# A selective state-space layer with a linear layer behind it: one Softplus per tile, and the residual sum of three batches on GpSimd

## The chip, the cores and the metric

One core of one Trainium2 chip. The metric is the device time of one execution in microseconds (us), here as the median of several runs. The kernel works in fp32 throughout.

## What is computed

For each of four batches, with `x` of 512 tokens x 512 channels and a context of 512 tokens x 256 channels:

```
xp    = in_proj(context)                       # 256 -> 512 channels
u     = silu(causal_conv4(xp) + conv_b)
dt, B, C = x_proj(u)                           # 16 + 16 + 16 rows
delta = softplus(dt_proj(dt) + dt_b)
state[t] = state[t-1] * exp(delta * A) + (delta * u) * B[t]    # 16 states per channel
y     = (sum over states of state * C + D * u) * silu(layernorm(x))
x1    = x + y
out   = x1 + layernorm(x1) @ sum(factors) / sqrt(8) + ffn_bias
```

## The kernel before, in words

Channels lie on the partitions in the scan: a batch is 4 channel tiles (e) of 128 x 512 tokens, times 16 states (n). A **unit** is one tile and one state, so that a batch has 64 units and the kernel 256 (k = 64 b + 4 n + e; the last batch takes its last four states tile by tile). A unit goes through all engines:

- ScalarE (ACT), L486: `decay = exp(delta * A)`. For each state it also makes four 128 x 512 tiles of `delta * u * B` with the tokens on the partitions (L516, "row").
- TensorE (PE), L728: four transposes bring that product into one of two PSUM tiles `dbu`.
- VectorE (DVE), L609: the scan `state = decay * state + dbu`.
- GpSimd (POOL), L427: `prod = state * c_row`, with C broadcast over the partitions by a DMA through DRAM.
- PE, L749: four transposing matmuls add `prod` into the sum `acc[e]` of its tile. They run four units behind (LAG).

The queues between them are short: 8 decays ahead of the scan (L485), 2 `dbu`, 5 states (L608), 8 products (L426).

Everything else is a **stage** (kinds such as `conv`, `usilu`, `dt`, `zstat`, `gate`, `x1`, `ffn`), and each engine's instruction stream is written out by hand: the tables PE_AT, ACT_AT, DVE_AT and POOL_AT (lines 24 to 85) give, for each batch, behind which unit of that engine each stage is issued; -12 is 12 units before the batch begins, in the batch ahead, and 71 lies 7 units into the next one. BANKS (lines 87 to 96) says which of the two spare PSUM banks each stage of PE takes; a bank comes free by the semaphore that `emptied` (L321) names. An engine executes in order, so a stage that waits holds back all behind it.

Of the stages these matter here:

- **Softplus.** PE `dt` (L790) leaves the projection in PSUM. DVE L645 adds the bias and caps at 30 into `work`; ACT L558 and L560 take exp and ln(1 + .); DVE L653 takes the larger of that and the uncapped value, and this is `delta`. Each of the 16 tiles thus takes four instructions on two engines. POOL `du` (L443) then makes `delta * u`, PE transposes it (L799), ACT copies it to `du_t` (L563), from which the rows are made. In batch 0 the first state goes without the rows, by `bu` (DVE, L650) and `direct` (POOL, L440).
- **The end of a batch.** ACT `zsilu` (L541) makes the gate from x, whose layernorm statistics come from DVE `zstat` (L629, L633); PE transposes it (L804), DVE `zcopy` copies it to `zs`. DVE `gate` (L663) multiplies `acc[e]` by it in PSUM, DVE `x1` (L667) adds that to x in `xin`. PE may start the next batch's sums in `acc[e]` only once `x1` has read it (L737). Then come the statistics (L675), the transposes of x1 (L816), their copies (L569), POOL's sum with the bias row (L450), the linear layer (L823) and its combination (L691), and the store.
- **Activation tables.** Silu lies in one table set, Exp and Ln in another. `preload_act_table_set` after the last `usilu` (L527) writes the way back; loads without a line of their own are put in ahead of the first function that needs them (L541). A batch's `zsilu` and the next batch's `usilu` stand together, so that one Silu load serves both; in all 11 loads run.

The queue of SyncE (SP) carries the DMAs in a fixed order: per batch the context of a later one, C of the next batch (store, then four broadcasts, each after the products that still read its place), the four stores of the output, then x of the batch after next (L398), which waits for those stores because it takes their buffer.

Of the kernel before, what the change touches and what calls it, by code (L numbers as in the profile page):

```python
# [10 lines left out]
P = 128  # L11
LN_EXP = "natural_log_exp_and_others"
SILU = "silu_and_others"
LN_EPS = 1e-5
SOFTPLUS_LINEAR = 30.0
# [26 lines left out]
ACT_AT = [
    dict(far=(-16, -14, -12), conv=(-15, -13, -11, -9), usilu=(-10, -8, -7, -6), xproj=(-5,), dt=(-4, -3, -1, 0),
         bt=(-2,), dut=(0.01, 1, 3, 4),
         row=(None, 5, 5.01, 5.02, 9, 14, 17, 21, 25, 29, 32.02, 41.04, 41.06, 44, 50, 53), zrstd=(5.03,),
         zsilu=(41, 41.01, 41.02, 41.03), x1t=(66.03, 69, 72, 79.01), rstd=(79,)),
    dict(conv=(-63.98, -32, -31.99, -26), usilu=(-22.95, -22.93, -22.92, -22.91), zrstd=(-19.99,), xproj=(-12,),
         dt=(-10.99, -10.98, -6.99, -3), bt=(-7,), dut=(-2.99, -1, -0.99, 1),
         row=(2, 2.01, 2.02, 3, 11, 18, 22, 25, 29, 33, 37.01, 39.08, 42, 50.01, 54.01, 56.01),
         zsilu=(39, 39.01, 39.02, 39.03), x1t=(67.03, 73, 75, 76.01), rstd=(92,)),  # L50
    dict(conv=(-47, -30, -27, -26.98), usilu=(-24.96, -24.95, -24.94, -24.93), xproj=(-14,), bt=(-13.98,),
         dt=(-10, -8, -6, -1), dut=(-0.99, 0, 0.01, 2),
         row=(3, 3.01, 3.02, 4, 14, 17.01, 21, 25, 29, 33, 37, 41, 44, 50.01, 50.05, 52.01), zrstd=(49,),
         zsilu=(50, 50.02, 50.03, 50.04), x1t=(66, 68, 70, 76), rstd=(101,)),
    dict(conv=(-52, -47, -19, -17), usilu=(-13.94, -13.93, -13.92, -13.91), xproj=(-12,), bt=(-11.98,),
         zrstd=(-11.97,), dt=(-11, -10.99, -6, -5.99), dut=(-4, -2, -1.99, -1),
         row=(0, 0.01, 0.02, 3, 12.01, 17, 21, 26, 29, 33, 38, 41, 41.01, 41.02, 41.03, 45),
         zsilu=(63, 63.01, 63.02, 63.03), x1t=(63.04, 63.05, 63.06, 63.07), rstd=(63.08,)),
]
DVE_AT = [  # L60
    dict(tap=(-22, -21, -20, -19, -18, -17, -16, -15, -14), dt=(-13, -12, -11, -7), soft=(-10, -8, -6, -2),
         bu=(-9, -5, -4, -3), zstat=(2, 2.01, 2.02, 2.03), zshift=(5,), zcopy=(36.01, 37, 37.01, 64),
         gate=(64.01, 67, 67.02, 70), x1=(64.02, 67.01, 67.03, 70.01), stats=(71, 71.01, 71.02, 71.03),
         wmean=(71.04, 71.05, 71.06, 71.07), ffn=(90, 92, 97.01, 119.01)),
    dict(tap=(-65, -64, -63, -33, -32, -31.99, -31.98, -31, -30, -29.99, -29, -28),
         zstat=(-23, -22.99, -22.98, -22.97), dt=(-13, -12.99, -10.99, -8.99), zshift=(-12.98,),
         soft=(-12, -11, -9, -7), zcopy=(40, 67, 67.01, 67.06), gate=(64, 67.02, 67.04, 68),
         x1=(64.01, 67.03, 67.05, 68.01), stats=(74.01, 82, 82.01, 82.02), ffn=(86, 102, 103, 106.02)),
    dict(tap=(-54, -53, -52, -35.99, -35, -34.99, -34.98, -34, -33, -32.99, -32, -31), dt=(-18, -15, -12, -9),
         soft=(-16, -13, -10, -8), zstat=(9, 9.01, 9.02, 22.01), zshift=(42,), zcopy=(44, 50.04, 67, 67.03),  # L70
# [803 lines left out]
```

## Time and profile before

| | us |
|---|---|
| median of 3 runs (466.6 to 469.16) | 467.08 |
| the profiled execution's own time | 467.27 |
| its span, first to last instruction | 465.4 |
| mean granted TensorE clock, share of full speed | 0.982 |

The span is 1.87 us shorter than the time of its own execution. Busy time is the union of an engine's instructions. What a stage is worth has to be read from the stretch in which it lies, since the engines take turns in being the fullest.

### The profile page before, as it was taken

To read this page: it belongs to the slowest core of one execution; us is meant where nothing else is said; L and a number is where in the kernel's file an instruction comes from. 1 tells how busy PE (TensorE), PEld (TensorE's weight loads), DVE (VectorE), ACT (ScalarE), POOL (GpSimd) and SP (SyncE) were. 2 spreads that over 40 slices of the span, in tenths; PEclk is the share of its full clock that TensorE was granted. 3 is DMA by queue.
4 is the path that set the end of the run, shared out by engine and by line. 5 is a ranking of instruction groups with operands and counts; after the bars stand their busy time and mean duration, and the time that the engine had idled before them with its cause. 6 is when DMAs were issued, how large, how long until landed. Compare 5 with 4: busy or idle time off the path is not lost.

```text
span 465.4 us, 7620 instructions
## 1 busy us (share of the span) xinstructions
PE 428.9 (92%) x2640; PEld 305.8 (66%) x2640; DVE 421.8 (91%) x487; ACT 406.1 (87%) x659; POOL 378.9 (81%) x307
## 2 busy tenths in 40 slices
PE   8896987879989999999999999999998999999997
PEld 3245766656777776676677766766576877777852
DVE  3589999999999998987999999999999999989982
ACT  4679999999899789999999878989999999999520
POOL 0379899879997599786996597997598799999961
PEclk9959999999999999999999999999989999999999
DMA  8785350551952001000057000012332000000012
GB/s 285 154 335 151 71 92 8 128 92 56 294 95 104 0 2 45 4 23 0 1 193 330 1 2 24 0 46 113 126 149 92 2 0 1 24 24 1 0 47 90
DMA packets 13494, 37.30 MB, mean 80 GB/s; under 512 B 1600, under 2 KB 1728, under 8 KB 11408
## 3 DMA queue, kind: packets, MB, share of 16 engines
q1 hardware_dynamic: 9184, 28.84, 16.5%
q0 software_dynamic: 3696, 7.34, 9.5%
q10 hardware_dynamic: 576, 0.64, 0.4%
q8 instruction: 21, 0.34, 0.3%
q14 instruction: 17, 0.14, 0.1%
HBM read 32.49 MB, written 4.33 MB: 79 GB/s over the span
## 4 chain that ended last, share of the span: by engine, by line
ACT 38%; PE 37%; DVE 8%; issue 5%; POOL 2%; DVEq 0%; ACTq 0%; POOLq 0%
ACT bx_t L516 17%; ACT decay L486 14%; PE dbu L728 12%; PE acc L749 9%; DVE state L609 5%; PE spare L823 5%; PE spare L767 2%; PE acc L823 2%; PE spare L790 2%; POOL prod L427 1%; PE spare L816 1%; PE acc L739 1%; ACT u L525 1%; ACT zs L541 1%; PE spare L775 1%
## 5 line engine op out<-in xcount | busy, mean ns | idle before, releaser
L427 POOL TENSOR_TENSOR prod<-state,c_row 128x512 f32<-128x512 f32 x256 | 323.7, 1358 | 45.7 <-DVE state L609 43.4
L609 DVE TENSOR_TENSOR_SCAN state<-decay,dbu 128x512 f32<-128x512 f32 x252 | 290.8, 1203 | 15.1 <-ACT decay L486 8.1
L486 ACT ACTIVATE decay<-delta,a_neg 128x512 f32<-128x512 f32 x256 | 168.7, 718 | 13.9 <-DVE state L609 13.7
L728 PE MATMUL dbu<-ident,bx_t 128*128 128x128 f32 x976 | 154.9, 282 | 16.1 <-DVE state L609 9.5
L749 PE MATMUL acc<-ident,prod 128*128 128x128 f32 x1024 | 156.7, 276 | 4.3 <-POOL prod L427 2.6
L516 ACT ACTIVATE bx_t<-du_t,bt 128x512 f32<-128x512 f32 x244 | 155.3, 715 | 1.1 <-PE dbu L728 0.8
L728 PEld LDWEIGHTS dbu<-ident,bx_t 128*128 128x128 f32 x976 | 109.3, 142 | 63.9 <-DVE state L609 33.3
L749 PEld LDWEIGHTS acc<-ident,prod 128*128 128x128 f32 x1024 | 120.1, 142 | 17.9 <-POOL prod L427 12.6
L823 PE MATMUL spare<-w_ffn,h_t 128*128 128x512 f32 x104 | 49.8, 595 | 0.6 <-DVE work L623 0.6
L443 POOL TENSOR_TENSOR work<-delta,u 128x512 f32<-128x512 f32 x16 | 21.3, 1341 | 7.9 <-DVE delta L653 7.9
L623 DVE SCALAR_TENSOR_TENSOR work<-spare,chan,work 128x511 f32<-128x511 f32 (+2 forms) x36 | 25.9, 730 | 0.4 <-ACT work L495 0.3
L767 PE MATMUL spare<-ctx_t,w_in 128*128 128x512 f32 x48 | 25.1, 647 | 1.3 <-DVE work L623 1.0
L823 PEld LDWEIGHTS spare<-w_ffn,h_t 128*128 128x128 f32 x104 | 17.6, 190 | 12.4 <-issue 11.5
L569 ACT COPY h_t<-spare 128x512 f32<-128x512 f32 x16 | 9.3, 582 | 13.1 <-PE spare L816 13.1
L450 POOL TENSOR_TENSOR xin<-xin,bias_row 128x512 f32<-128x512 f32 x12 | 15.1, 1277 | 5.3 <-PE spare L816 5.0
L775 PE MATMUL spare<-u,w_xp 128*48 128x512 f32 x32 | 15.5, 601 | 2.3 <-ACT u L525 2.2
L739 PE MATMUL acc<-d_diag,u 128*128 128x128 f32 x128 | 16.9, 275 | 0.0
L691 DVE SCALAR_TENSOR_TENSOR xin<-spare,xrs,xin 128x512 f32<-128x512 f32 x13 | 9.6, 740 | 7.2 <-PE spare L823 6.5
L739 PEld LDWEIGHTS acc<-d_diag,u 128*128 128x128 f32 x128 | 15.6, 192 | 0.5 <-issue 0.5
L767 PEld LDWEIGHTS spare<-ctx_t,w_in 128*128 128x128 f32 x48 | 8.8, 206 | 9.5 <-issue 6.6
L558 ACT ACTIVATE work<-work 128x512 f32<-128x512 f32 x16 | 10.0, 624 | 4.2 <-DVE work L645 4.2
L790 PE MATMUL spare<-xdbl,w_dt 16*128 16x512 f32 x24 | 12.9, 630 | 0.6 <-ACT xdbl L551 0.3
(86 smaller groups left out, 335.3 us busy)
## 6 DMA issues: line engine op xcount, KB each, us to landing
c_row<-c_scratch SPq DMA_DIRECT2D x16, 1024.0 KB, 6.7
w_ffn<-factors POOLq DMA_DIRECT2D x7, 1024.0 KB, 8.9
xin<-x SPq DMA_DIRECT2D x4, 1024.0 KB, 6.3
out<-xin SPq DMA_DIRECT2D x16, 256.0 KB, 2.0
ctx_t<-ctxT SPq DMA_DIRECT2D x3, 512.0 KB, 4.6
w_ffn<-factors SPq DMA_DIRECT2D x1, 1024.0 KB, 9.4
ctx_t<-ctxT ACTq DMA_DIRECT2D x2, 256.0 KB, 4.6
w_in<-winT SPq DMA_DIRECT2D x2, 256.0 KB, 4.2
```

The costliest lines, as they stand in the source:

```text
L427: nc.gpsimd.tensor_tensor(prod[:, k % SPR], state[:, k % SST], c_row[:, n], ALU.mult).then_inc(multiplied, 1)
L443: nc.gpsimd.tensor_tensor(work[:, j], delta[:, b % 2, j], u[:, j], ALU.mult).then_inc(du_ready, 1)
L486: nc.scalar.activation(decay[:, k % SDA], delta[:, b % 2, e], ACT.Exp, scale=a_neg[:, e, n:n + 1]).then_inc(decay_ready, 1)
L516: nc.scalar.activation(row_tiles(b, j)[:, t], du_t[:, b % 2, t], ACT.Copy, scale=bt[:, b % 2, t, DR + j:DR + j + 1]).then_inc(bx_ready, 1)
L609: nc.vector.tensor_tensor_scan(state[:, k % SST], decay[:, k % SDA], bu[:, k] if k < ET else dbu[k % SDBU][:], 0.0, ALU.mult, ALU.add).the ...
L623: nc.vector.scalar_tensor_tensor(out=work[:, e, s:], in0=bank_of["conv", b, e][:, :L - s], scalar=taps[:, e, DC - 1 - s:DC - s], in1=work[ ...
L728: last = nc.tensor.transpose(dbu[k % SDBU][:, t * P:(t + 1) * P], row[:, t, e * P:(e + 1) * P], ident[:])
L739: last = nc.tensor.matmul(acc[e][:, t * P:(t + 1) * P], u[:, e, t * P:(t + 1) * P], d_diag[:, e], start=(t == 0), stop=False, skip_group_c ...
L749: last = nc.tensor.matmul(acc[e][:, t * P:(t + 1) * P], prod[:, k % SPR, t * P:(t + 1) * P], ident[:], start=False, stop=(n == NS - 1), is ...
L767: last = nc.tensor.matmul(bank[:], w_in[:, c, i * P:(i + 1) * P], ctx_t[:, c], start=(c == 0), stop=(c == KT - 1))
L790: nc.tensor.matmul(bank[:], w_dt[:, j * P:(j + 1) * P], xdbl[0:DR, :], start=True, stop=True).then_inc(dt_done, 1)
L823: last = nc.tensor.matmul(bank[:], h_t[:, i, c], w_ffn[:, c], start=(c == 0), stop=(c == ET - 1))
```

## The change

- ACT `dt` reads the projection from PSUM and makes `delta` with one ACTIVATE Softplus, with the bias in it. DVE's `dt` and `soft`, ACT's Exp and Ln and three semaphores go. Softplus has a table set of its own: in batch 0 it is loaded after `usilu` in place of the Exp and Ln set, in the others ahead of the first `dt`, and the Exp and Ln set is loaded after the last `dt` of every batch.
- In batches 0 to 2 `gate` writes its product to `zs` in SBUF rather than into `acc[e]`, and `x1` becomes a stage of POOL, which adds `zs` to `xin`. In the last batch both stay on DVE as they were.
- PE starts the next sums once `gate` has run, rather than `x1`.
- All placement tables and banks are written anew.

The core of the diff; of the tables the lines of stages that the prediction speaks of:

```diff
+SOFTPLUS = "softplus"
-SOFTPLUS_LINEAR = 30.0
...
                     if j == ET - 1:
-                        nc.scalar.preload_act_table_set(LN_EXP)
+                        nc.scalar.preload_act_table_set(LN_EXP if b else SOFTPLUS)
...
                 elif kind == "dt":
-                    act.wait_ge(dt_capped, k + 1)
-                    nc.scalar.activation(work[:, j], work[:, j], ACT.Exp).then_inc(dt_exp, 1)
-                    act.wait_ge(dt_exp, k + 1)
-                    nc.scalar.activation(work[:, j], work[:, j], ACT.Ln, bias=1.0).then_inc(dt_ln, 1)
+                    act.wait_ge(dt_done, k + 1)
+                    nc.scalar.activation(delta[:, b % 2, j], bank_of[kind, b, j][:], ACT.Softplus,
+                                         bias=b_dt[:, j:j + 1]).then_inc(delta_ready, 1)
+                    if j == ET - 1:
+                        nc.scalar.preload_act_table_set(LN_EXP)
...
-                elif kind == "dt":
-                    dve.wait_ge(dt_done, k + 1)
-                    nc.vector.tensor_scalar(work[:, j], bank_of[kind, b, j][:], b_dt[:, j:j + 1], SOFTPLUS_LINEAR,
-                                            ALU.add, ALU.min).then_inc(dt_capped, 1)
...
-                elif kind == "soft":
-                    dve.wait_ge(dt_ln, k + 1)
-                    nc.vector.scalar_tensor_tensor(out=delta[:, b % 2, j], in0=bank_of["dt", b, j][:],
-                                                   scalar=b_dt[:, j:j + 1], in1=work[:, j], op0=ALU.add,
-                                                   op1=ALU.max).then_inc(delta_ready, 1)
...
-                    nc.vector.tensor_tensor(acc[j][:], acc[j][:], zs[:, j], ALU.mult).then_inc(y_gated, 1)
+                    nc.vector.tensor_tensor(acc[j][:] if b == END else zs[:, j], acc[j][:], zs[:, j],
+                                            ALU.mult).then_inc(y_gated, 1)
...
+                elif kind == "x1":
+                    pool.wait_ge(y_gated, k + 1)
+                    tile = xin[:, b % 2, :, j * P:(j + 1) * P]
+                    nc.gpsimd.tensor_tensor(tile, zs[:, j].rearrange("p (t c) -> p t c", c=P), tile, ALU.add).then_inc(
+                        x1_added, 1)
...
-                    pe.wait_ge(x1_ready, ET * (b - 1) + e + 1)
+                    pe.wait_ge(y_gated, ET * (b - 1) + e + 1)
```

The new places of some stages, by engine and batch (before -> after):

| stage | batch 0 | batch 1 | batch 2 | batch 3 |
|---|---|---|---|---|
| ACT `dt` | -4 to 0 -> -9 to -6 | -11 to -3 -> -1 | -10 to -1 -> -34 | -11 to -6 -> -1 |
| POOL `du` | -8 to -3 -> -8 to -3 | -12 to -8 -> -7 | -16 to -8 -> -39 | -11 to -8 -> -9 |
| ACT `xproj` | -5 -> -10 | -12 -> -12 | -14 -> -45 | -12 -> -2 |
| DVE `zstat` | 2 -> -16 to -13 | -23 -> -46 | 9 to 22 -> -8 | -14 -> -9 |
| `x1` | DVE 64 to 70 -> POOL 67 | DVE 64 to 68 -> POOL 66 to 69 | DVE 64 to 68 -> POOL 62 to 74 | DVE, unchanged |
| last `ffn` on DVE | 119 -> 111 | 106 -> 114 | 127 -> 127 | at the end |

In batch 0 a negative place orders the head only, in which no unit runs: DVE's `zstat` now stands between the second and the third of its nine `tap` instructions (L623), where before it stood behind unit 2.

## Rows read from the trace of the kernel before

**Rows 1.** The page's first part: busy us, share of the span, instructions

```profile
PE 428.9 (92%) x2640; PEld 305.8 (66%) x2640; DVE 421.8 (91%) x487; ACT 406.1 (87%) x659; POOL 378.9 (81%) x307
```

**Rows 2.** Busy us of each engine by stretch, then clock and DMA share

```profile
core 0: us, PE busy (x) PEld busy (x) DVE busy (x) ACT busy (x) POOL busy (x), PEclk, DMA share, GB/s
46.00:103.00 57.00, 47.81 (x340) 36.45 (x339) 55.75 (x59) 56.74 (x90) 50.80 (x42) 1.00 0.42 79
103.00:138.00 35.00, 32.03 (x213) 24.38 (x212) 33.36 (x35) 33.72 (x60) 33.69 (x28) 0.95 0.57 143
138.00:157.00 19.00, 18.82 (x128) 14.64 (x127) 18.76 (x27) 16.62 (x29) 11.70 (x10) 1.00 0.28 82
157.00:247.00 90.00, 86.20 (x541) 61.26 (x539) 81.80 (x85) 85.39 (x137) 78.88 (x65) 1.00 0.13 47
247.00:356.00 109.00, 104.18 (x663) 76.41 (x662) 106.56 (x127) 98.81 (x162) 89.69 (x73) 0.98 0.19 74
356.00:443.00 87.00, 82.05 (x597) 65.83 (x596) 82.75 (x86) 79.83 (x129) 81.23 (x66) 1.00 0.05 19
```

**Rows 3.** The page's chain that ended last, by engine

```profile
ACT 38%; PE 37%; DVE 8%; issue 5%; POOL 2%; DVEq 0%; ACTq 0%; POOLq 0%
```

**Rows 4.** Groups by line, what the change takes out: busy, mean ns | idle before

```profile
L645 DVE TENSOR_SCALAR work<-spare,chan 128x512 f32<-128x512 f32 x12 | 8.9, 741 | 0.5 <-PE spare L790 0.2
...
L653 DVE SCALAR_TENSOR_TENSOR delta<-spare,chan,work 128x512 f32<-128x512 f32 x12 | 8.7, 731 | 0.0
...
L558 ACT ACTIVATE work<-work 128x512 f32<-128x512 f32 x16 | 10.0, 624 | 4.2 <-DVE work L645 4.2
...
L560 ACT ACTIVATE work<-work 128x512 f32<-128x512 f32 x16 | 10.1, 632 | 0.5
```

**Rows 5.** Groups by line, the nearest to what it adds, and du

```profile
L525 ACT ACTIVATE u<-work,chan 128x512 f32<-128x512 f32 x16 | 10.6, 712 | 1.3 <-POOL work L435 1.0 <-DVE work L623 0.3
...
L527 ACT ACT_TABLE_LOAD x4 | 5.1, 1283 | 0.1
...
L667 DVE TENSOR_TENSOR xin<-acc,xin 128x512 f32<-128x512 f32 x16 | 11.1, 692 | 0.5
...
L450 POOL TENSOR_TENSOR xin<-xin,bias_row 128x512 f32<-128x512 f32 x12 | 15.1, 1277 | 5.3 <-PE spare L816 5.0 <-DVE xmv L684 0.2
...
L443 POOL TENSOR_TENSOR work<-delta,u 128x512 f32<-128x512 f32 x16 | 21.3, 1341 | 7.9 <-DVE delta L653 7.9
```

**Rows 6.** The timeline of ACT around a table load: start, us, instruction

```profile
96.11 1.93 ACT L525 ACTIVATE u<-work,chan 128x512 f32<-128x512 f32 x3
98.07 1.28 ACT L527 ACT_TABLE_LOAD   x1
99.36 1.95 ACT L486 ACTIVATE decay<-delta,a_neg 128x512 f32<-128x512 f32 x3
```

**Rows 7.** The timeline of the head, four engines

```profile
20.35 3.02 PE L790 MATMUL acc<-xdbl,w_dt 16*128 16x512 f32 x6 [0.76 <-ACT xdbl L551]
...
24.07 0.74 DVE L653 SCALAR_TENSOR_TENSOR delta<-acc,chan,work 128x512 f32<-128x512 f32 x1
...
24.91 1.27 POOL L443 TENSOR_TENSOR work<-delta,u 128x512 f32<-128x512 f32 x1 [7.88 <-DVE delta L653]
...
37.05 7.46 ACT L516 ACTIVATE bx_t<-du_t,bt 128x512 f32<-128x512 f32 x12
...
37.93 4.68 POOL L427 TENSOR_TENSOR prod<-state,c_row 128x512 f32<-128x512 f32 x3
...
38.97 0.66 DVE L629 BATCH_NORM_STATS2 zst<-xin 128x6 f32<-128x512 f32 x1
...
42.14 1.55 DVE L609 TENSOR_TENSOR_SCAN state<-decay,h_t 128x512 f32<-128x512 f32 x1
```

**Rows 8.** DMA issues: KB each, median us from issue to landing

```profile
xin<-x SPq DMA_DIRECT2D x4, 1024.0 KB, 6.3
out<-xin SPq DMA_DIRECT2D x16, 256.0 KB, 2.0
```

More of the change, by code:

```diff
@@ L41 @@
 ]
 ACT_AT = [
[L43 to L58, printed above, removed]
+    dict(far=(-21, -18, -17), conv=(-20, -19, -16, -14), usilu=(-15, -13, -12, -11), xproj=(-10,),
+         dt=(-9, -8, -7, -6), bt=(-5,), dut=(-4, -3, -1, 3),
+         row=(None, 4, 4.01, 4.02, 8, 12, 16, 19, 28, 32, 34.01, 39, 43, 49, 49.06, 52), zrstd=(17,),
+         zsilu=(49.01, 49.02, 49.03, 49.04), x1t=(76, 76.02, 76.03, 77), rstd=(78,)),
@@ L59 @@
+    dict(conv=(-63.95, -11, -10, -9.98), usilu=(-7.96, -7.95, -7.93, -7.92), xproj=(-2,),
+         dt=(-1, -0.99, -0.98, -0.97), dut=(-0.96, -0.95, -0.93, -0.92), zrstd=(-0.94,), bt=(0,),
+         row=(1, 1.01, 1.02, 3, 11, 16, 17.01, 25, 29, 32, 38, 42, 42.01, 42.02, 43, 45),
+         zsilu=(63, 63.01, 63.02, 63.03), x1t=(63.04, 63.05, 63.06, 63.08), rstd=(63.07,)),
 ]
 DVE_AT = [
[L61 to L70, printed above, removed]
-         gate=(64, 64.02, 67.01, 68), x1=(64.01, 64.03, 67.02, 68.01), stats=(69, 82, 82.01, 93),
-         ffn=(94, 101, 127.02, 127.05)),
@@ L73 @@
-    dict(tap=(-59, -58, -57, -54.97, -54, -53.98, -24, -23.99, -23.98, -23.97, -23, -21.99),
-         zstat=(-14, -13.99, -13.98, -13.97), dt=(-12, -11.98, -10, -9.99), zshift=(-11.99,),
-         soft=(-11, -10.99, -9, -8), zcopy=(59, 60, 61, 62), gate=(63, 63.03, 63.06, 63.08),
-         x1=(63.01, 63.04, 63.07, 63.09), part=(63.1, 63.11, 63.12, 63.13), stats=(63.14, 63.15, 63.16, 63.17),
-         ffn=(63.18, 63.19, 63.2, 63.21)),
+    dict(tap=(-18, -17, -12, -11, -10, -9, -8, -7, -6), zstat=(-16, -15, -14, -13), bu=(-5, -4, -3, -2), zshift=(17,),
+         zcopy=(45, 45.01, 45.02, 47), gate=(64, 64.01, 65, 66.01), stats=(70.01, 70.02, 70.03, 70.04),
+         wmean=(72.01, 72.02, 72.03, 72.04), ffn=(86, 93, 99, 111)),
@@ new lines @@
+    dict(tap=(-65, -64, -63, -34, -28, -24, -23.99, -23, -22, -21.99, -21, -20), zstat=(-46, -45.99, -45.98, -45.97),
+         zshift=(8,), zcopy=(65, 66.01, 67.01, 68.01), gate=(66, 67, 68, 69), stats=(71, 71.01, 71.02, 72),
+         ffn=(97, 108, 109, 114.01)),
+    dict(tap=(-62, -61.98, -61.97, -61.96, -61, -60, -59.99, -59, -58, -55, -54, -53),
+         zstat=(-8, -7.99, -7.98, -7.97), zshift=(-7,), zcopy=(51, 51.01, 52, 52.01), gate=(64, 64.01, 65, 66),
+         stats=(79, 79.01, 79.02, 79.03), ffn=(80, 94, 102, 127.04)),
@@ L78 @@
+    dict(tap=(-66, -65, -46, -18, -17.99, -17.98, -17.97, -17, -16, -15.99, -15, -14),
+         zstat=(-9, -8.99, -8.98, -8.97), zshift=(-5,), zcopy=(58, 59, 60, 61), gate=(63, 63.02, 63.05, 63.07),
+         x1=(63.01, 63.03, 63.06, 63.09), part=(63.08, 63.1, 63.11, 63.12), stats=(63.13, 63.14, 63.15, 63.16),
+         ffn=(63.17, 63.18, 63.19, 63.2)),
 ]
 POOL_AT = [
-    dict(tap=(-12, -11, -10), factor=(None, -9, 2, 15, 28, 38, 50, 59), du=(-8, -6, -4, -3), direct=(-7, -5, -2, -1),
-         bias=(71, 90, 90.01, 95)),
```

82 lines of the change are left out of this document (46 added, 36 removed).

## The prediction, made before the changed kernel was run

> **What bounds the kernel now.** I read the busy shares of the page first. PE is at 92% of the span, DVE at 91%, ACT at 87%, POOL at 81% [rows 1]: no engine has much room, and an average over stages can't say which one limits. The busy times by stretch do (the number behind the times is the stretch's length, then come PE, its weight loads, DVE, ACT, POOL) [rows 2]. From 46 to 103 us, in batch 0, ACT is busy 56.74 of 57 us: it is the bound, with DVE close behind at 55.75. From 103 to 138 ACT, POOL and DVE all stand at 33.4 to 33.7 of 35. At the entry to batch 1, 138 to 157, PE (18.82) and DVE (18.76) both fill 19 us. From 157 to 247 PE leads with 86.2 of 90, and DVE has room (81.8). From 247 to 356 DVE leads with 106.56 of 109, PE has 104.18. From 356 to 443 DVE (82.75), PE (82.05) and POOL (81.23) are near each other in 87. The chain of waits says the same from another side: ACT 38%, PE 37%, DVE only 8% of the span [rows 3]. So the reader is to see that DVE is full without being the one that most of the chain runs through.
>
> **The change, part by part.** DVE loses both its Softplus instructions. Twelve of the sixteen tiles stand in the rows at 741 and 731 ns [rows 4]; the four of batch 0 take as long, so 16 x (0.741 + 0.731) = 23.6 us. It loses twelve residual sums of 692 ns [rows 5], 8.3 us. DVE goes from 421.8 to some 390 us.
>
> ACT loses Exp and Ln, 10.0 + 10.1 = 20.1 us [rows 4]. It gains 16 Softplus. No such operation is in the trace; its shape, bias operand and engine are those of the Silu at L525, 10.6 us for sixteen [rows 5], and that is what I take. The range's ends are the Exp alone, 10.0 us, and the whole pair that it replaces, 20.1 us [rows 4]. It also gains table loads: one more in batch 0 (there the Softplus load takes the place of one that was there) and two in each of batches 1 to 3, seven in all. A load is 1283 ns [rows 5], and the timeline shows nothing lost around it: the third Silu ends at 98.04, the load runs from 98.07, the next Exp starts at 99.36 [rows 6]. So +9.0 us, and ACT's sum is -20.1 + 10.6 + 9.0 = -0.5 us: **ACT stays as full as it is**. Its 4.2 us of waiting for DVE ahead of the Exp [rows 4] go, most of them in the head.
>
> A rule of the Trainium skill speaks against this part. "ScalarE: Activation LUTs", section "What ACT_TABLE_LOAD costs", has each switch as the load of about 1283 ns and a drain of about 1380 ns, 2.66 us together, and its rules advise grouping functions by table set, which a set of its own for Softplus works against. By that page seven loads would be 18.6 us and ACT's sum +9.1 us. The trace agrees on the load and shows no drain beside it.
>
> POOL gains twelve sums of two SBUF operands, for which L450 (1277 ns) is the same form [rows 5]: +15.3 us, to 394 us. Each is 1.8 times what it cost on DVE. PE's work stays; it only gets `acc[e]` one DVE instruction, 0.69 us, earlier for the next batch.
>
> The sum over engines is then PE 429, ACT 406, POOL 394, DVE 390, against 429, 406, 379, 422. The fullest engine is not relieved; what can be gained is the time in which PE stood idle because of DVE.
>
> *Head.* Before, PE starts the projections at 20.35, the first `delta` is written from 24.07 to 24.81, and POOL starts on it at 24.91 [rows 7]. With one ACTIVATE behind the first matmul, cap, Exp, Ln and maximum (0.74 + 0.62 + 0.63 + 0.73 = 2.7 us) become 0.7, and bt's and other work no longer lies between; I take -2.6 for the pieces on the path, waits included. Against that, `zstat` (four pairs of instructions, from 38.97 to 42.14 = 3.2 us [rows 7]) moves into the chain of taps, on which everything in the head hangs: +3.2. Its x was issued early; if it were late, taps would wait (0 to 2 us more). So the first `delta` comes some 0.5 us later than before. But all four now come 0.7 us apart, so POOL's eight instructions before the first product run back to back, 8 x 1.28 = 10.2 us where they took 13.0 (24.91 to 37.93), and the 3.2 us of `zstat` no longer hold up the fourth scan at 42.14. The head ends near 25.4 + 10.2 = 35.6 instead of 37.93: **-2.3 us**, which ACT's rows (from 37.05, twelve in one piece [rows 7]) inherit, and from them the stretch in which ACT is the bound.
>
> *Batch 0* from 46 to 103 us: ACT is at 99.5%, its work unchanged: 0. From 103 to 138 DVE loses 8 x 0.74 = 5.9 us, but ACT and POOL at 96% stay: -1. *Entry to batch 1*: PE at 99%: 0; POOL gets four sums and all four bias sums here, 5.1 + 3.8 us more in a stretch in which it was busy 11.7 of 19, so it is covered; without that cover it would cost up to 1.6 us (8.9 less the 7.3 free). *157 to 247*: PE is the bound, DVE had room: -1. *247 to 356*: DVE at 97.8% falls by some 8.7 us (a batch's Softplus, 5.9, and its four sums, 2.8); PE is next at 104.18. If PE fills 98% rather than 95.6%, 106.3: -2.7. *356 to 443*: PE at the same 98% would give 83.7, but POOL's 81.23 hold it, with up to four sums more, so I take -2.
>
> *Waits that the change adds.* `du` on POOL now stands 7 and 9 units ahead of batches 1 and 3, while the Softplus it needs stands behind the last decay of the batch before. ACT can be at most 8 decays ahead of the scan. In batch 3 `du` follows product 183 and the Softplus follows decay 191, which may start when scan 183 has ended: decay 0.7, load 1.28, Softplus 0.7 make 2.7 us, of which product 183 covers 1.3. POOL waits 1.4 us, with products, PE's transposes of `du` and, behind them in PE's queue, the next `dbu` waiting too: **+1.5**. In batch 1 the place leaves two units more: 0 if ACT is that far ahead. In batch 2 all of it is made 30 units early. Before, `du` waited for `delta` only once, 7.9 us in the head [rows 5]. The other new place is `zstat` of batch 3, five units behind the last `ffn` of batch 1: store 2.0 and load 6.3 us [rows 8] with their issue make about 9 us, five units at the mean pace (405 us / 256 = 1.58) 7.9: 0 to 1.3 us, partly covered by the scan's lead; I take 0.
>
> Sum: -2.3 - 1 - 1 - 2.7 - 2 + 1.5 = -7.5. The profiled execution goes from 467.27 to 459.8. It stood 0.2 above the median, so I say 459.6.
>
> **The rivals.** A difference of 0.5%, 2.3 us, is about what a measurement of this kernel can tell from none.
>
> *More than that.* Relief of DVE lets its queue run ahead everywhere, and PE fills 99% of 157 to 443. PE's work there is 272.4 us, which makes 275 of 286: -11, with the head and batch 0 -14.3, some 453. For it: DVE at 97.8% with PE at 95.6% is what two coupled queues look like. Against: from 157 to 247 DVE had room and PE still idled 3.8 us.
>
> *Nothing.* PE and ACT are the bound everywhere and the head's gain is taken back at the entry to batch 1, where PE is at 99%: -2.3 and +1.5, 466.5. The two engines' 75% of the chain [rows 3] speak for it. To the same end comes a Softplus that costs as much as Exp and Ln: ACT +9.5 us, of which batch 0 has none to spare: 2.4 us per batch; at worst, with none of it covered, 9 us on the forecast, 468.6.
>
> *Slower*: **the wait for delta at the batch entries**. ACT at 99.5% in batch 0 has no lead to speak of. If it is 4 rather than 8 decays ahead when POOL reaches `du` of batch 1, the missing four come with a row each at 0.61 x 8 = 4.9 us, and POOL stands for up to 5 us; at batch 3 with the same lack 1.4 + 4.9 = 6.3. PE stands as long behind its transposes of `du`. That is +11.3 against the -9 of all else (the sum without its 1.5): 469.6, and with Softplus at the pair's cost some 474. It decides from the point at which ACT's lead is less than about five decays. Against it: POOL has the eight products to catch up in, and they may run while ACT and PE prepare the rows.
>
> *The change doesn't do what it says*: Softplus might run as more than one instruction. That is the pair's cost again, within the two cases above.
>
> **How the numbers follow.** Chances: forecast (455 to 464.7) 0.52, more than that (below 455) 0.20, nothing (464.7 to 469.4) 0.15, slower (above 469.4) 0.13. Faster thus 0.72. The likeliest time is that of the sum, 459.6. The range reaches down to 450.5, a little below the first rival's 453, and up to 469, which takes in the nothing case and leaves the slower one out.
>
> **What would show each step.** L645 and L653 absent, sixteen Softplus near 0.7 us, 18 table loads with no gap behind; DVE near 390 us, POOL near 394, ACT within 2 of 406. POOL's first product near 35.6. PE at 97 to 98% of the stretches behind batch 0. POOL's wait in front of `du` of batch 3 between 1 and 2 us, none in batch 1. I would be wrong if POOL waits over 4 us at a batch entry, if Softplus is well over 0.8 us, if the taps wait for x in the head, or if PE's share in 157 to 443 stays at 95%.

## The result and the profile after

The changed kernel takes 483.87 us (482.97 to 484.38, four runs), the kernel before 467.05 beside it: a ratio of 1.035, 95% interval 1.031 to 1.038. The forecast was 459.6, with a range up to 469. The profiled execution took 483.96 us, span 482.2, mean granted clock of TensorE 0.953; before it was 467.27, 465.4 and 0.982. A second set of runs of the changed kernel, beside the experiments, gave 483.08. One execution each of two kernels below was far slower (816 and 598 us) and is left out of their numbers.

The page's first part answers to [rows 1]:

```profile
PE 440.9 (91%) x2640; PEld 313.4 (65%) x2640; DVE 391.5 (81%) x443; ACT 407.3 (84%) x650; POOL 394.6 (82%) x319
```

The groups by line, of what the change adds (busy, mean ns | idle before):

```profile
L442 POOL TENSOR_TENSOR work<-delta,u 128x512 f32<-128x512 f32 x16 | 20.0, 1268 | 13.3 <-ACT delta L557 13.3
L438 POOL TENSOR_TENSOR xin<-zs,xin 128x512 f32<-128x512 f32 x12 | 15.3, 1285 | 1.3 <-DVE zs L654 1.3
L557 ACT ACTIVATE delta<-spare,chan 128x512 f32<-128x512 f32 x12 | 7.8, 684 | 7.1 <-PE spare L784 7.1
```

Busy times came out as worked: DVE 391.5 (forecast 390), ACT 407.3 (406), POOL 394.6 (394), a Softplus 684 ns (0.66 assumed). Only PE, whose 2640 matmuls did not change in number, is 12 us longer, at a lower clock. The scan on DVE, in the page of before and in that of after:

```profile
L609 DVE TENSOR_TENSOR_SCAN state<-decay,dbu 128x512 f32<-128x512 f32 x252 | 290.8, 1203 | 15.1 <-ACT decay L486 8.1
L609 DVE TENSOR_TENSOR_SCAN state<-decay,dbu 128x512 f32<-128x512 f32 x252 | 291.0, 1204 | 48.5 <-PE dbu L722 23.2 <-issue 11.3 <-ACT decay L485 11.2
```

So DVE did 30 us less, and its scans waited 33 us more. The chain of waits of this execution breaks off after a quarter of the span and isn't used. The busy times by stretch, against [rows 2]:

```profile
46.00:103.00 57.00, 47.78 (x342) 39.48 (x342) 51.04 (x51) 50.72 (x84) 50.53 (x42) 0.92 0.36 56
157.00:247.00 90.00, 86.97 (x549) 62.75 (x549) 75.86 (x86) 85.16 (x136) 80.88 (x66) 1.00 0.13 44
247.00:356.00 109.00, 103.55 (x639) 75.03 (x638) 97.30 (x110) 96.58 (x154) 91.05 (x73) 0.96 0.19 73
```

In 46 to 103, where ACT was full before (56.74), no engine is full now and the clock column has fallen from 1.00 to 0.92. A table of starts shows where the time went. It is made from the timeline: the start (us) of POOL's product of a unit, in five kernels that come up below ("padded" is explained there).

| unit | before | after | before, padded | after, padded | after, both places, padded |
|---|---|---|---|---|---|
| 0 (batch 0) | 37.9 | 40.2 | 36.0 | 39.9 | 35.3 |
| 64 (batch 1) | 138.1 | 147.4 | 136.1 | 143.8 | 139.1 |
| 128 (batch 2) | 246.7 | 257.2 | 244.0 | 252.8 | 248.1 |
| 168 | 313.2 | 317.7 | 310.4 | 313.3 | 308.5 |
| 192 (batch 3) | 355.9 | 373.4 | 352.9 | 362.2 | 357.8 |
| span | 465.4 | 482.2 | 462.4 | 470.7 | 466.3 |
| clock | 0.982 | 0.953 | 0.992 | 0.974 | 0.985 |

After minus before is +2.3 us at the head, +7.0 in batch 0, +1.2 in batch 1, +7.0 in batch 2 (6.0 gained up to unit 168, then 13.0 lost at the entry to batch 3), and -0.7 from there on: 16.8 in all.

**The entry to batch 3.** The timeline of the changed kernel, engine by engine (start, us, instruction, idle before):

```profile
347.11 2.73 PE L784 MATMUL spare<-xdbl,w_dt 16*128 16x512 f32 x4 [1.23 <-ACT xdbl L550]
349.78 1.12 PE L743 MATMUL acc<-ident,prod 128*128 128x128 f32 x4
...
353.38 3.78 PE L784 MATMUL spare<-xdbl,w_dt 16*128 16x512 f32 x4
...
347.97 1.28 ACT L557 ACT_TABLE_LOAD   x1
349.27 1.30 ACT L557 ACTIVATE delta<-spare,chan 128x512 f32<-128x512 f32 x2
355.49 0.69 ACT L557 ACTIVATE delta<-spare,chan 128x512 f32<-128x512 f32 x1 [4.92 <-PE spare L784]
...
356.26 1.27 POOL L442 TENSOR_TENSOR work<-delta,u 128x512 f32<-128x512 f32 x1 [3.73 <-ACT delta L557]
...
360.86 1.22 DVE L609 TENSOR_TENSOR_SCAN state<-decay,dbu 128x512 f32<-128x512 f32 x1 [6.09 <-PE dbu L722]
```

There are two spare banks and four projections (two matmuls each). The first two fill the banks from 347.11 on, and ACT has emptied them by 350.57; but in PE's table four other groups (L743 and L722, twice each) stand ahead of the other two projections. The third Softplus waits 4.92 us for its projection, POOL's `du` 3.73 behind that, and the scan, whose `dbu` stands behind all of this in PE's queue, 6.09. PE is not idle in that time, it is slow (the windows; behind the engines come the granted clock and the DMA share):

```profile
345.00:350.00 5.00, 3.77 (x13) 1.58 (x12) 3.92 (x8) 4.70 (x8) 1.58 (x2) 0.81 0.13 46
350.00:355.00 5.00, 5.00 (x18) 3.88 (x18) 2.79 (x4) 0.57 (x1) 2.49 (x2) 0.50 1.02 426
355.00:360.00 5.00, 5.00 (x17) 3.24 (x16) 0.00 (x0) 3.29 (x5) 3.31 (x3) 0.50 0.39 164
```

From 350 to 360 us PE is busy throughout at 0.50, its level of 1.2 GHz; four transposes take 1.06 us there and 0.60 at 2.4 GHz. DVE has no instruction at all from 355 to 360. The clock is at one of two levels, so twice (1 - clock) times the span gives the time at the lower one: 16.8 us before, 45.3 after.

**The head.** First product at 40.19 in this execution. Other kernels below with the same order ahead of it had it at 37.8 (a5_entry3), 38.5 (a0_again) and 41.5 (a3_entry3), so the 2.3 us against before are within what one execution differs from another.

```profile
27.02 0.69 ACT L557 ACTIVATE delta<-acc,chan 128x512 f32<-128x512 f32 x1 [1.53 <-PE acc L784]
...
27.80 3.71 POOL L442 TENSOR_TENSOR work<-delta,u 128x512 f32<-128x512 f32 x3 [7.60 <-ACT delta L557]
33.12 2.50 POOL L434 TENSOR_TENSOR h_t<-h_t,delta 128x512 f32<-128x512 f32 x2 [1.61 <-DVE h_t L646]
...
40.19 4.33 POOL L421 TENSOR_TENSOR prod<-state,c_row 128x512 f32<-128x512 f32 x2
```

**Batch 0.** Windows of the changed kernel; before, PE had 4.41 and 4.44 us of work in the same two windows at a clock of 1.00:

```profile
65.00:70.00 5.00, 2.74 (x22) 2.03 (x19) 4.38 (x4) 4.62 (x10) 4.76 (x4) 1.00 0.41 44
70.00:75.00 5.00, 1.38 (x8) 1.01 (x8) 4.86 (x10) 4.95 (x9) 1.29 (x1) 0.67 0.91 165
75.00:80.00 5.00, 4.70 (x28) 4.58 (x29) 4.37 (x5) 2.17 (x4) 4.24 (x4) 0.65 0.00 2
```

DVE runs `zshift` (2.51 us from 67.28) and, from 70.84 to 74.0, the eight instructions of batch 1's `zstat` between its scans. PE, waiting for the scans, does 4.1 us of work in the first two windows, and in the second of them its clock falls. This pair of stages is at another place in batch 0 than before.

### The profile page after: what moved, and what is told of

It is laid out like the page before. It is cut to its first block and busy times, and to the rows that moved or that the text cites. A ratio compares the mean times of both kernels' runs of the same rounds, so it can differ in the third digit from the quotient of the medians.

```text
span 482.2 us, 7580 instructions
## 1 busy us (share of the span) xinstructions
PE 440.9 (91%) x2640; PEld 313.4 (65%) x2640; DVE 391.5 (81%) x443; ACT 407.3 (84%) x650; POOL 394.6 (82%) x319
## 5 line engine op out<-in xcount | busy, mean ns | idle before, releaser
L485 ACT ACTIVATE decay<-delta,a_neg 128x512 f32<-128x512 f32 x256 | 166.7, 714 | 12.1 <-DVE state L609 11.7
L722 PE MATMUL dbu<-ident,bx_t 128*128 128x128 f32 x976 | 157.0, 284 | 20.0 <-DVE state L609 14.2
L743 PE MATMUL acc<-ident,prod 128*128 128x128 f32 x1024 | 157.9, 278 | 2.0 <-POOL prod L421 1.1
L722 PEld LDWEIGHTS dbu<-ident,bx_t 128*128 128x128 f32 x976 | 110.4, 143 | 66.2 <-DVE state L609 39.3
L743 PEld LDWEIGHTS acc<-ident,prod 128*128 128x128 f32 x1024 | 121.9, 143 | 14.0 <-issue 6.8
L761 PE MATMUL spare<-ctx_t,w_in 128*128 128x512 f32 x48 | 28.1, 711 | 5.3 <-DVE work L623 4.6
L442 POOL TENSOR_TENSOR work<-delta,u 128x512 f32<-128x512 f32 x16 | 20.0, 1268 | 13.3 <-ACT delta L557 13.3
L623 DVE SCALAR_TENSOR_TENSOR work<-spare,chan,work 128x511 f32<-128x511 f32 (+2 forms) x36 | 25.8, 731 | 0.4 <-ACT work L494 0.3
L769 PE MATMUL spare<-u,w_xp 128*48 128x512 f32 x32 | 17.0, 659 | 3.6 <-ACT u L524 3.6
L438 POOL TENSOR_TENSOR xin<-zs,xin 128x512 f32<-128x512 f32 x12 | 15.3, 1285 | 1.3 <-DVE zs L654 1.3
L784 PE MATMUL spare<-xdbl,w_dt 16*128 16x512 f32 x24 | 14.7, 730 | 1.3 <-ACT xdbl L550 1.2
L429 POOL TENSOR_TENSOR work<-work,prod 128x509 f32<-128x509 f32 x3 | 3.3, 1085 | 15.1 <-ACT prod L498 11.2
```

The costliest lines, as they stand in the source:

```text
L442: nc.gpsimd.tensor_tensor(work[:, j], delta[:, b % 2, j], u[:, j], ALU.mult).then_inc(du_ready, 1)
L485: nc.scalar.activation(decay[:, k % SDA], delta[:, b % 2, e], ACT.Exp, scale=a_neg[:, e, n:n + 1]).then_inc(decay_ready, 1)
L623: nc.vector.scalar_tensor_tensor(out=work[:, e, s:], in0=bank_of["conv", b, e][:, :L - s], scalar=taps[:, e, DC - 1 - s:DC - s], in1=work[ ...
L722: last = nc.tensor.transpose(dbu[k % SDBU][:, t * P:(t + 1) * P], row[:, t, e * P:(e + 1) * P], ident[:])
L743: last = nc.tensor.matmul(acc[e][:, t * P:(t + 1) * P], prod[:, k % SPR, t * P:(t + 1) * P], ident[:], start=False, stop=(n == NS - 1), is ...
L761: last = nc.tensor.matmul(bank[:], w_in[:, c, i * P:(i + 1) * P], ctx_t[:, c], start=(c == 0), stop=(c == KT - 1))
```

## The experiments

Seventeen further kernels and the changed one again, beside runs of the kernel before. Every time is a median, every ratio is to the kernel before on the same chip.

**Part by part, in the order of before.** First the Softplus alone, without its table set:

```diff
 # the kernel before: the four instructions of a tile become
+nc.scalar.activation(delta[:, b % 2, j], bank_of[kind, b, j][:], ACT.Relu, bias=b_dt[:, j:j + 1])
```

> The kernel before, in its own tables, with one ACTIVATE (Relu in place of Softplus, no added table load) for cap, Exp, Ln and maximum. Placement theory: the relief of VectorE by 23.6 us and of ScalarE by 9 us is worth something where the stages are well placed, 454 to 462 us. If the relief is worth nothing because TensorE bounds: 465 to 468.

463.95 us, 0.990 (0.984 to 0.996). It leaves out the exponential and the logarithm. DVE has 21.6 us less to do (400.2 busy) and ACT 9.2 (396.9), in the order of before, and the time falls by 3 us: neither of the two held the kernel back by more. Then the real one, with its loads:

```diff
-ACT.Relu
+ACT.Softplus   # a load ahead of each run of them, LN_EXP behind it
```

> The kernel before in its own tables with the real Softplus: one ACTIVATE per tile, near the old places of Exp and Ln, and eight to fifteen more table loads than before; the residual sum stays on VectorE. If the operation is good and only the new tables are bad: like the Relu version in the same tables, 462 to 466 us. If table loads or the operation cost ScalarE what they are long: 470 us or above.

479.63 us, 1.022 (1.016 to 1.027). By entry, the profiled execution (484.78) against that of the version above (463.93): +1.7 us at the head, then +4.4, +10.7 and +4.4 for four, eight and four more loads. If the loads themselves were the price, fewer would cost less:

```diff
 # the version above; ACT, PE and POOL tables so that each batch's four stand together
-         dt=(-10.99, -10.98, -6.99, -6.98), bt=(-7,)
+         dt=(-6.99, -6.98, -6.97, -6.96), bt=(-6.95,)
```

> The kernel before with the real Softplus, the four of a batch in one group behind the last of delta's products, so that two table loads a batch are enough (8 more than before less one, where the version with pairs and singles had 17 more); x1 stays on DVE. Theory that the loads were the price of the version with 481 us: about 9 loads fewer at the 1.1 to 1.3 us read there, 468 to 472, level with the kernel before or just above. Rival: what costs is that Softplus in a group holds delta back, as in the changed kernel, so that batches 1 to 3 enter 3 to 5 us later each, and the time is 475 to 482 in spite of fewer loads.

479.03 us, 1.022 (1.017 to 1.028), with 18 loads for the 28 of the version above (11 before). That is 0.6 us less; 15 of the 16 us above the version without them stay, as the rival has it. But the regrouping also moved PE's, ACT's and POOL's stages, so what ten loads fewer gained and what later `delta` cost are not told apart by it.

The sum x1 alone:

```diff
 # the kernel before: x1 of batches 0 to 2 from DVE's table to POOL's
+         x1=(64, 67, 67.01, 70), bias=(71, 90, 90.01, 95)),
```

> The kernel before, in its own tables, with the residual sum of the first three batches on GpSimd (units 64, 67, 67, 70 in batch 0 and about the same in the others). Placement theory: 464 to 469 us, no great difference either way. GpSimd theory: 472 or above.

480.59 us, 1.025 (1.018 to 1.033). In the timeline at the entry to batch 1:

```profile
142.47 1.08 PE L824 MATMUL spare<-ident,xin 128*128 128x128 f32 x4 [3.88 <-POOL xin L445]
...
145.35 1.22 DVE L615 TENSOR_TENSOR_SCAN state<-decay,dbu 128x512 f32<-128x512 f32 x1 [4.74 <-ACT decay L492]
```

PE stands 3.88 us for x1, which on POOL stands behind five products (134.42 to 140.59), and the scan behind it 4.74. Later places for PE's transposes did not mend it:

```diff
-         x1t=(66, 69, 69.5, 73),
+         x1t=(69.5, 70, 70.5, 73.5),   # and so in each batch, with what follows
```

> The kernel before in its own tables, residual sum on GpSimd, and now TensorE's transposes of x1 (and what hangs on them) issued two to four units later than in the first GpSimd version, which took 480.6 us. If that version lost because TensorE stood behind a sum that GpSimd reaches late: 466 to 473 us. If GpSimd's time itself costs: still 477 or above.

483.87 us, 1.028 (1.022 to 1.035).

**Part by part, in the order of after.** x1 back on DVE:

```diff
-         x1=(67, 67.01, 67.02, 67.03), bias=
+         bias=                          # POOL; in DVE's table x1 behind each gate, for which PE waits again
```

> The changed kernel with the residual sum of all batches back on VectorE, right behind each gate, and its placement tables otherwise kept. Placement theory (the loss comes from where the new tables put the stages at the batch entries): 481 to 487 us, about as slow as the changed kernel at 483.9. GpSimd theory (the twelve sums on GpSimd cost it): at least 8 us less, 476 or below.

489.77 us, 1.044 (1.036 to 1.052). In these tables x1 on POOL is a gain. And the Softplus there:

```diff
-ACT.Softplus   # with seven more loads
+ACT.Relu       # without them; leaves out exponential and logarithm
```

> The changed kernel with Relu in place of Softplus and without the seven added table loads (delta is then max(v, 0); the ACTIVATE has the same shape and operands). Table theory (9 us of loads on ScalarE, and a dear Softplus, made it slower): 470 us or below. Placement theory: only what the loads hold up at the batch entries comes back, 1 to 6 us, so 478 to 483, and the wait of the third tile at the entry to batch 3 is still there.

482.1 us, 1.028 (1.021 to 1.035): the seven loads and the function together are worth 1.8 us here at most; 1.4 of it are there at the first product (38.8), less than it differs between executions, and nothing is added later. So neither part is the loss in this order, though each costs 10 us or more in the other. What remains are the rewritten places, and the clock.

**Places.** Batch 3's entry near its places of before, with one more pair of loads, and `zsilu`, bias sums and banks moved to suit (not shown):

```diff
-dict(conv=(-69.49, -69.48, -18, ..., -16.49), xproj=(-10, ...), dt=(-9, -8.99, -7, -6.99), bt=(-4.5,)
+dict(conv=(-69.49, -69.48, -24, ..., -19.99), xproj=(-13.5, ...), bt=(-12,), dt=(-11.99, -11, -8.5, -8.49)
```

> The changed kernel with the entry to batch 3 put near the places of the kernel before: x projection at -12 instead of -2 on ScalarE, Softplus in two pairs at -11 and -6 instead of four behind the last decay, du at -11 to -8. If that entry is where the loss arises: 470 to 478 us, and the three instructions that waited there (third Softplus 4.9 us, du 3.7 us, scan 6.1 us) wait under 1.5 us each. Rival (the loss sits in the earlier entries and comes back whatever is done here): 481 or above.

495.73 us, 1.052 (1.045 to 1.060): a miss. Taps and convolutions went back into a stretch that now holds other work; that this is the reason was not tested. The statistics of z:

```diff
-zstat=(-16, -15, -14, -13)   zstat=(-46, -45.99, -45.98, -45.97)
+zstat=(2, 2.01, 2.02, 2.03)  zstat=(-23, -22.99, -22.98, -22.97)
```

> The changed kernel with the layernorm statistics of batches 0 and 1 at their old places (behind unit 2 instead of in the head, 23 instead of 46 units ahead). If they cost the head their 3.2 us: the first product comes 2 to 3 us sooner and the whole takes 479 to 482 us; if the slack further on swallows it, 483 to 485.

Four runs: 480.37, 484.0, 482.58 and 471.99 us. In the profiled run (480.37) the first product comes 3.0 us earlier (37.2) and the gain stays to the end. Batch 0 still takes 106.6 us for 107.2, although batch 1's `zstat` has left the place at 70 us; the clock is now down at its new place too (0.69 and 0.63 from 100 to 110 us). The four runs differ by more than the edit is worth, and with them the clock: 0.952 to 0.957 in the first three, 0.975 in the last. That made me look at the clock as a cause of its own. Then a smaller edit at batch 3, on ACT alone:

```diff
-usilu=(-7.96, ...), xproj=(-2,), dt=(-1, -0.99, -0.98, -0.97)
+usilu=(-7.96, ...), xproj=(-6,), dt=(-4, -3.99, -3.98, -3.97)
```

> The changed kernel with ScalarE's part of batch 3's entry moved ahead by three to four units and nothing else: the projection's copy from -2 to -6, the four Softplus from -1 to -4. In the changed kernel the two spare banks of PSUM hold delta's first two products from -9 on, PE stands behind them, and ScalarE drains them only at -1. Placement theory: with the drain earlier PE refills the banks earlier, the 4.92 us wait of the third Softplus, the 3.73 us of du and the 6.09 us of the scan at unit 192 shrink together to under 6 us, and the time is 2 to 5 us less, 479 to 482. Clock theory (the entry is dear because PE is granted 1.2 GHz there, whatever the order): the half clock falls there all the same and the time stays within 1 us of 484.

477.91 us, 1.021 (1.015 to 1.027); from unit 168 to 192 it takes 49.9 us where the changed kernel takes 55.7. The clock there is 1.00, so this doesn't tell order from clock. The expectation above has the banks full from -9 on, which the trace of the changed kernel doesn't show: its first projection there starts at 347.11, behind `xdbl`, and what the edit moves is `xdbl` itself. In batch 1, in which nothing was edited, this execution lost 5.9 us in one place, by DVE's `zshift`, an instruction on 128 x 4 elements:

```profile
163.70 5.44 DVE L638 SCALAR_TENSOR_TENSOR zshift<-zmv,zrs 128x4 f32<-128x4 f32 x1
161.72 4.94 POOL L449 TENSOR_TENSOR xin<-xin,bias_row 128x512 f32<-128x512 f32 x4
166.63 2.48 POOL L421 TENSOR_TENSOR prod<-state,c_row 128x512 f32<-128x512 f32 x2
172.71 1.06 PE L722 MATMUL dbu<-ident,bx_t 128*128 128x128 f32 x4 [5.18 <-DVE state L609]
```

It ends at 169.14, 0.03 us behind the end of these two rows of POOL's; the last section takes this up. Both edits:

> The edit above together with the earlier one on zstat (batch 0's four variance products at 2 in place of -16, batch 1's at -23 in place of -46). Placement theory: the gains add, 3.6 us at the head and 2 to 5 at batch 3's entry, 475 to 478. If instead a later stage makes up for what is gained (DVE or PE as the bound in the middle), it is no faster than the better of the two alone, 480.

473.25 us, 1.014 (1.005 to 1.022); they add.

**The clock.** The four projections of `delta` contract over 16 rows. Padded with zeros to 128, they give the same result:

```diff
-w_dt = sb("w_dt", [DR, DI])
-xdbl = sb("xdbl", [R, L])
+w_dt = sb("w_dt", [P, DI])     # both set to zero once, at the start, by DVE
+xdbl = sb("xdbl", [P, L])
-nc.tensor.matmul(bank[:], w_dt[:, j * P:(j + 1) * P], xdbl[0:DR, :], ...
+nc.tensor.matmul(bank[:], w_dt[:, j * P:(j + 1) * P], xdbl[:], ...
```

> The changed kernel with delta's 16-row contraction padded with zeros to 128 rows (four matmuls of 512 columns a batch; weights and rows zeroed once at the start by DVE, the weight's load issued behind that). The result and the order are the same. A probe of whether the granted clock hangs on these four matmuls: if the half-clock stretch around batch 3's entry (about 350 to 363 us) goes, the time falls by 4 to 8 us, to 476 to 480; if the clock does not hang on them, the trace keeps its stretches and the time is 484, or 1 us more for the two memsets and the later load at the head.

471.73 us (469.64 to 479.48, ten runs; 469.9 without the three slowest), 1.006 (1.002 to 1.009): **12 us off the changed kernel, in the same order** (but for the two settings to zero and the weight's load behind them, at the start). The same places of its timeline and windows:

```profile
342.72 1.96 PE L789 MATMUL spare<-xdbl,w_dt 128*128 128x512 f32 x4 [1.22 <-ACT xdbl L553]
...
346.26 1.88 PE L789 MATMUL spare<-xdbl,w_dt 128*128 128x512 f32 x4
...
347.32 0.69 ACT L560 ACTIVATE delta<-spare,chan 128x512 f32<-128x512 f32 x1 [1.18 <-PE spare L789]
...
350.12 2.33 DVE L612 TENSOR_TENSOR_SCAN state<-decay,dbu 128x512 f32<-128x512 f32 x2 [1.88 <-issue]
```

```profile
340.00:345.00 5.00, 3.78 (x19) 2.16 (x18) 3.32 (x6) 4.70 (x8) 2.18 (x2) 1.00 0.03 7
345.00:350.00 5.00, 5.00 (x36) 3.77 (x34) 3.20 (x5) 3.63 (x5) 4.36 (x4) 1.00 0.99 415
350.00:355.00 5.00, 4.94 (x43) 4.26 (x42) 4.51 (x5) 4.96 (x12) 5.00 (x5) 1.00 0.53 220
```

PE waits 1.22 us for `xdbl` where it waited 1.23, in the same order; but the clock holds at 1.00, PE's second pair of projections (x4) comes 3.5 us after the first and not 6.3, the Softplus waits 1.18 for 4.92 and the scan 1.88 for 6.09. From unit 168 to 192: 48.9 us for 55.7. The stretch at 65 to 80 us keeps its half clock (0.77, 0.50 and 0.71 in the same three windows), so that one hangs on something else. The pad also moves the start, and so all that follows, by fractions of a microsecond; but the other pairs of kernels with and without it agree. With `x1` on DVE (a1_x1_dve above, e2_x1dve_pad below) the clock at batch 3's entry was 0.55 and 0.50 from 355 to 365 us and, padded, 1.00 from 350 to 360. In the kernel before, the windows at the projections of batches 1 and 3, and then the same windows padded:

```profile
115.00:120.00 5.00, 5.00 (x24) 3.87 (x23) 5.00 (x6) 4.87 (x9) 3.76 (x4) 0.66 1.00 332
340.00:345.00 5.00, 4.89 (x28) 4.32 (x28) 4.98 (x7) 4.52 (x9) 5.00 (x5) 0.66 0.31 126
```

```profile
115.00:120.00 5.00, 4.52 (x26) 2.96 (x27) 5.00 (x7) 4.39 (x9) 4.50 (x4) 1.00 1.00 310
340.00:345.00 5.00, 4.14 (x36) 3.66 (x35) 4.91 (x5) 4.43 (x8) 5.00 (x5) 1.00 0.00 0
```

Does the pad help any kernel? The changed kernel again, both places with the pad, and the kernel before with it:

> The changed kernel itself, unchanged, beside the other runs of this call. If its loss is its own, 483 to 485 at a clock of 0.953, with half-clock stretches at the head, near 75 us and from 350 us on. If that clock was a matter of the chip or the day, 470 to 480 at 0.97.

483.08 us, 1.034 (1.030 to 1.038), clock 0.956, with its stretch at half clock at the same entry.

> Pad, batch 3's entry and zstat together. If pad and places repair the same loss (the half clock at batch 3's entry, which both took away), they don't add: 468 to 472. If they are separate losses of 12 and 11 us, 461 to 464, which would be below the kernel before and near my forecast of 459.6.

468.4 us (466.7 to 475.7, ten runs; 467.8 without the three slowest), 0.998 (0.994 to 1.002), level with the kernel before. Pad and places are worth 12 and 11 us each and 15 together: at batch 3 they mend the same loss (units 168 to 192 take 48.9 us with the pad, 49.9 with the places, 49.3 with both).

> The kernel before with the same pad. It has some 17 us at the half clock by its own trace, 10 of them ahead of the first product. If the pad helps every kernel, 460 to 464, and the difference of 17 us to the changed kernel stays 8 or more. If it helps only where the order starves PE (the changed kernel), 466 to 468, unchanged.

464.21 us (464.01 to 464.8), 0.993 (0.991 to 0.995): **a little faster than both kernels**, and the fastest version here that leaves nothing out. Its time at half clock falls from 16.8 to 7.4 us; 1.9 of the 3 us are there at the first product. The difference between the two kernels, padded, is 7.5 us where it was 16.8.

The parts again, with the pad:

> The kernel before with x1 on GpSimd (480.6 without the pad), padded. If what x1 on GpSimd cost was the half clock at the entries, 468 to 472. If it was order (POOL's products late behind x1, PE waiting for x1 at the entries), it stays at 477 to 481.

477.75 us, 1.022 (1.020 to 1.024): 13.5 above the padded kernel before, as much as without the pad. The pad does not mend this loss, and its clock stays at 0.975 to 0.978, where the padded kernel before has 0.992 to 1.00. PE's wait for x1 (3.88 us above) makes the order the likely start of it.

> The kernel before with the real Softplus and its 17 more loads at the old places, padded. Compare with the padded kernel before, 464.2. If the 1.1 to 1.3 us per load read there are order (ScalarE's lead too short at the entries), 474 to 478; if half of them were the clock, 468 to 471.

480.64 us, 1.025 (1.019 to 1.032), at a clock of 0.982: 16.4 above. The pad does not mend this one either. The scan's waits for decays (us in total, times, longest), first in this kernel, then in the padded kernel before, say that ACT is what is late:

```profile
DVE state L614 <- ACT decay L488: 27.4, 16, 7.1
```

```profile
DVE state L612 <- ACT decay L487: 8.0, 8, 2.6
```

ACT has 14 us more to do than there (419.6 for 405.5). The longest of these waits, 7.05 us, ends at 248.00, and from 228.71 to 243.59 ACT runs five table loads between decays. So in this version the loads, put singly where the scan needs ACT, are a likely price; grouping them takes the loads away and brings a later `delta` instead, at about the same time.

> The changed kernel with x1 back on VectorE behind the gates, padded. Compare with the padded changed kernel, 471.7 (469.6 to 479.5). If x1 on GpSimd is a gain in these tables, as the 6 us without the pad said, 475 to 479. If those 6 us were the clock, 470 to 473.

481.78 us, 1.027 (1.020 to 1.035): 10.0 above the padded changed kernel. By unit it loses 2.8, 2.5 and 3.4 us at the three entries, each near the four sums of a batch on DVE, 4 x 0.69 us: there DVE is on the path, even with an average busy share of 84%. So relief of DVE is worth something at these entries.

## Why the prediction was wrong

The busy times of DVE, ACT and POOL were right to 2 us, that of PE was 12 us short; the time was off by 24 us. The sum treated the engines' relief as time, and it had no term for PE's clock and none for the loop through PE's queue at the entry to batch 3.

- **Softplus and its loads.** Right. 684 ns against 0.66 us assumed; 18 loads at 1283 ns, no gap (the load starts at 347.97, the Softplus at 349.27). Taking them away is worth 1.8 us of 483.9. "ScalarE: Activation LUTs" in the Trainium skill, section "What ACT_TABLE_LOAD costs", would have 7 x 2.66 = 18.6 us, an estimate from its figure; the trace shows no drain. The grouping by table set that the rules of this page advise went with 0.6 us less in the order of before.
- **Head, -2.3.** No gain came: 40.19 for 35.6, and 37.8 to 41.5 in the other executions of this order, for 37.93 before. `zstat` in the chain of taps takes 3.2 us there, as I had put down, and without it the head was 3.0 us shorter in one pair of executions and 4.6 in another (39.9 to 35.3, padded). But POOL's eight instructions didn't run back to back: they took 12.4 us, with 1.61 of waiting for `h_t`, and began 2.4 us later than worked out, at 27.80.
- **Batch 0: 0, then -1.** Wrong: +7.0. Of it 3.2 go with the pad (3.8 between the padded kernels). The other 3.8 stay open: DVE's `zshift` and `zstat` hold the scans, and with them PE, back near 70 us, but with batch 1's `zstat` moved away batch 0 still takes 103.8 us, padded. I looked at ACT's work, which was unchanged, and not at what the new tables put between DVE's scans.
- **Entry to batch 1 and 157 to 247: 0 and -1.** +1.2 between units 64 and 128, an error of 2 us.
- **247 to 356: -2.7.** The step that failed by most. I let the relief of DVE (8.7 us of work) pass to PE as a higher share. Up to unit 168 the order did gain 6.0 us, more than I said; then the entry to batch 3 cost 13.0. Padded, the gain is 5.9 and the loss 6.4, so the new tables only move work of batch 3's prologue from one side of unit 168 to the other, and the other 6.6 us go with the pad, at the place where the clock was 0.50.
- **The added wait at batch 3, +1.5.** The right place, the wrong price. I worked out POOL's wait as decay, load and Softplus. The real one has a loop through PE: two banks for four projections, refilled behind four other groups, at 1.2 GHz. Its visible waits are 1.48, 3.73 and 0.44 us on POOL, 5.65 in all, and 6.09 on the scan. The rival "the wait for delta at the batch entries" had this mechanism nearest, at 469.6 to 474 with a chance of 0.13; but its condition, an ACT without lead, was not met: ACT had done its first two Softplus at 350.6 and stood for PE.
- **356 to 443: -2.** -0.7 from unit 192 to the end. PE filled 95.5% of 157 to 443, which the prediction had named as a sign of being wrong.
- **PE's work stays 429.** Wrong: 440.9, with the same number of matmuls at a clock of 0.953 (429.9 with the pad). No term and no rival of the prediction had the clock, although the rows that it used showed 0.95 and 0.98 in two stretches [rows 2].

**What is shown and what is not.** Shown: 12 us of the changed kernel's time go when only the four projections of `delta` in each batch are padded, 3 to 4 of the kernel before, and the half clock behind these projections goes with it. That the whole difference of 8 to 9 us is clock is argued; 6.6 of it lie at the entry to batch 3, where the clock is seen to differ. Shown: 2 to 3 us more go with the places of `zstat` and of batch 3's Softplus; in the profiled pair all of it lies ahead of the first product. Some 4 us between the best version of the changed kernel and the padded one of before, mostly in batch 0 (103.8 us for 100.1), are not taken apart further. That x1 and Softplus cost 10 to 16 us each in the old order, and in the new one x1 on POOL gains 6 to 10 us and Softplus costs at most 2, says that the rewrite of the tables belongs to the change; that the 17 us are their "price" is not so.

## What to carry to other kernels

Where engines run in order with short queues, busy time taken off one is not yet time: here 30 us off DVE came back as 33 us of waiting, and in the old order 21.6 us off DVE and 9 off ACT gave 3 us. A single instruction at an entry can still count: 8 us of sums put back on DVE cost 6 to 10 us. Read a new schedule by its entries: which bank or buffer is drained behind what, and what stands in the refilling engine's queue. And put TensorE's granted clock down as a term of its own, per stretch; where it falls at the place of a small contraction, padding that with zeros is a cheap thing to try.

## What the runs showed of the hardware

- The granted clock went with the contraction's rows and not only with how long PE stood: with 16 rows it fell to 0.50 at batch 3's entry in both sets of runs of the changed kernel, with 128 rows, in the same order and after the same wait (1.22 us), it stayed at 1.00. In each of the six pairs of kernels with and without the pad the mean clock was higher with it. What it is in the padded matmul that holds the clock is open. A matmul of this form had a mean of 730 ns in the one and 612 in the other; at full clock the shortest took 587 and 592 ns, so the pad itself costs next to nothing:

```profile
L784 PE MATMUL spare<-xdbl,w_dt 16*128 16x512 f32 x24 | 14.7, 730 | 1.3 <-ACT xdbl L550 1.2
```

```profile
L789 PE MATMUL spare<-xdbl,w_dt 128*128 128x512 f32 x24 | 11.9, 612 | 1.3 <-ACT xdbl L553 1.2
```

- "TensorE: Matmul & The Clock Gate" in the Trainium skill, section "A second HAM failure mode: psum-queue depth-cycling", has short pauses between groups of matmuls as a cause for the clock to fall, seen in a bf16 kernel. The windows at 65 to 80 us agree: PE stands 2.56 us for the scan ahead of 71.07, and the clock falls. At batch 3 the pause was the same with and without the pad, so there it was not the pause alone.
- One kernel's time spreads with its clock: the padded changed kernel took 469.6 to 469.9 us at 0.981 to 0.985, and 477.8 to 479.5 at 0.968 to 0.971.
- How long DVE's `zshift` takes hangs on POOL. It ran 80 times in the 20 profiled executions. In 63 of them it took 0.29 us or more, and each of these ended 0.015 to 0.031 us behind the end of an instruction of POOL: from 67.28 for 2.51 us, to 69.79, where POOL's two products run from 66.77 to 69.76. At 247.76, where POOL stands, it took 0.14. Which part of the instruction waits is open, but where it stands against POOL's unbroken rows is worth up to 5.3 us of DVE.
